# Feed-forward's second product in four steps with a wait each, and the constants of the plan set anew

## The edit

The second product becomes four steps, one per block of `hidden`, each of which waits for its own block; the bank is taken by the first and given back after the fourth, and a block of `hidden` may be overwritten once its own step is done. The constants of the plan take new values: leads and lengths, the order of some half samples in WOVEN, the filler threshold (0.45 to 0.72), the queue limits (9 and 9 to 2 and 3), AHEAD, and SOONER, which now also moves the rotation and the high halves ahead. The first narrow cross attention (L1c) takes its maxima over two banks at once, and a maximum waits for the low part of its own half of the channels only. Some durations that the plan assumes change, as does the address form of a GpSimd step whose condition adds no new steps. Hunks that set only assumed durations or that form are left out.

```diff
@@ -122,12 +122,13 @@
         self.of = self.j = self.first = None
 
 
-FIRST_SOONER = [0.0]
-LEAD = {"L0s": 31.0, "L0c": 9.0, "L1s": 15.5, "L1c": 13.5, "L2s": 28.5, "L2c": 9.0, "L3s": 20.0, "L3c": 11.5}
-LENGTH = {"L0s": 31.0, "L0c": 9.5, "L1s": 8.5, "L1c": 6.5, "L2s": 29.0, "L2c": 6.5, "L3s": 12.0, "L3c": 6.5}
-HALF_MAXIMA = ("L1c", "L1s", "L3c", "L3s")
+FIRST_SOONER = [0.0, -2.0]
+LOW_ON_POOL = 0
+LEAD = {"L0s": 31.0, "L0c": 12.5, "L1s": 13.5, "L1c": 18.0, "L2s": 28.5, "L2c": 9.5, "L3s": 18.5, "L3c": 11.0}
+LENGTH = {"L0s": 35.5, "L0c": 11.5, "L1s": 10.0, "L1c": 5.5, "L2s": 33.5, "L2c": 6.5, "L3s": 14.0, "L3c": 6.5}
+HALF_MAXIMA = ("L1s", "L3c", "L3s")
 HALF_SCORES = ()
-FF_LENGTH = [10.0, 17.0, 17.0, 12.0]
+FF_LENGTH = [9.0, 15.5, 17.5, 11.0]
 
 
 class Plan:
@@ -159,8 +160,8 @@
         return k
 
 
-WOVEN = ("c00 c01 c10 c11 c20 c21 c30 c31 n00 n01 n10 n11 n20 n21 n30 n31 k00 k01 k10 k11 k20 k21 k30 k31",
-         "c00 c01 c10 c11 c20 c21 c30 c31 n00 n01 n10 n11 n20 n21 n30 n31 k00 k01 k10 k11 k20 k21 k30 k31")
+WOVEN = ("c00 c01 c10 c11 c20 c21 c30 c31 n00 n01 n10 n11 n20 n21 n30 n31 k00 k01 k10 k11 k20 k30 k21 k31",
+         "c00 c10 c01 c11 c20 c21 c30 c31 n00 n01 n10 n11 n20 n21 n30 n31 k00 k01 k10 k11 k20 k21 k30 k31")
 
 
 def block_order():
...
@@ -576,9 +577,10 @@
     for k, (p, t) in enumerate(turns):
         key = tm + 0.85 * span * k / len(turns)
         for j in ((0, 1) if a.name in HALF_MAXIMA else (None,)):
-            fill = pl.add("max", "pe", key, mm, [*G.low, old2 and old2.parts], mode=mode, banks=2 if j is None else 1,
+            low = [x for x in G.low if x.p in (None, p)]
+            fill = pl.add("max", "pe", key, mm, [*low, old2 and old2.parts], mode=mode, banks=2 if j is None else 1,
                           G=G, p=p, t=t)
-            red = pl.add("reduce", "dve", key + 0.01, rd if j is None else 0.5 * rd + 37, [fill, old2 and old2.parts],
+            red = pl.add("reduce", "dve", key + 0.01, rd if j is None else 0.5 * rd + 30, [fill, old2 and old2.parts],
                          G=G, p=p, t=t)
             red.frees = [fill]
             fill.fill = red.fill = fill
...
@@ -770,7 +772,7 @@
         ups.append(up)
     for c in range(FC):
         up = ups[c]
-        act = pl.add("act", "act", key + 0.02 * c, 570, [up, pl.hidden_free, *(ups[:2] if c == 0 else [])], s=s)
+        act = pl.add("act", "act", key + 0.02 * c, 570, [up, pl.hidden_free[c], *(ups[:2] if c == 0 else [])], s=s)
         last = act
         if two:
             gate = pl.add("gate", "dve", key + 0.02 * c, 680, [act, up], s=s)
@@ -781,13 +783,16 @@
         up.c = act.c = c
         up.layer = act.layer = layer
         up.load, up.h = load, h
-        act.up, act.hold = up, pl.hidden_free
+        act.up, act.hold = up, pl.hidden_free[c]
         hidden.append(last)
-    down = pl.add("down", "pe", key + 1, 4 * 858, hidden, banks=1, s=s)
-    down.layer, down.hidden = layer, hidden
-    pl.hidden_free = down
+    downs = []
+    for c in range(FC):
+        down = pl.add("down", "pe", key + 1 + 0.01 * c, 858, [hidden[c], *downs[-1:]], banks=0 if c else 1, s=s)
+        downs.append(down)
+        down.layer, down.hidden, down.c, down.holder = layer, hidden[c], c, downs[0]
+    pl.hidden_free = downs
     st = pl.add("x_add", "dve", key + 1, 660, [down, pl.x[s]], s=s)
-    st.frees, st.fill, st.src, st.first, st.down, st.layer = [down], down, pl.x[s], True, True, layer
+    st.frees, st.fill, st.whole, st.src, st.first, st.down, st.layer = [downs[0]], downs[0], down, pl.x[s], True, True, layer
     pl.x[s] = st
 
 
@@ -798,14 +803,14 @@
 SAME = dict(pe=0, act=150, dve=120, pool=110)
 ENGINES = ("pe", "act", "dve", "pool", "sp")
 MARGIN, OTHER_ROWS, ROWS_ISSUE = 30, 0.0, 16
-AHEAD, SPARE = 25.0, 2
-SOONER = {"values": -4.7, "less": 21.1, "keep": -4.9}
+AHEAD, SPARE = 39.0, 2
+SOONER = {"values": -4.7, "less": 21.1, "keep": -1.9, "rotate": 4.2, "hi": 3.0}
 MOST_WAITING = {"max": 3, "scores": 2}
 SWITCH_NS, SWITCH_KEY, TABLE_NS = 95, 2.0, 1285
 LOOK_BACK, WARM_NS = 3400.0, 216.0
-LIVELY = 0.45
+LIVELY = 0.72
 QUEUED = ("max", "scores", "turn", "project", "spread", "v")
-MOST_QUEUED = {"act": 9, "dve": 9}
+MOST_QUEUED = {"act": 2, "dve": 3}
 FREEING = 0.0
 WAITED = 0.0
 FF_URGENT = 30.0
@@ -1655,12 +1660,11 @@
                             last = nc.tensor.matmul(banks[:, st.bank + b, :], weight, hs[:, st.s, :],
                                                     start=True, stop=True)
                     else:
-                        if fresh("pe", st.hidden[-1]):
-                            pe.wait_ge(*done(st.hidden[-1]))
+                        if fresh("pe", st.hidden):
+                            pe.wait_ge(*done(st.hidden))
                         name = {0: "L0ff2", 1: "L1w2", 2: "L2ff2", 3: "L3ff2"}[st.layer]
-                        for c in range(FC):
-                            last = nc.tensor.matmul(bank(st), w(name, c * P), hidden[:, c, :],
-                                                    start=c == 0, stop=c == FC - 1)
+                        last = nc.tensor.matmul(bank(st.holder), w(name, st.c * P), hidden[:, st.c, :],
+                                                start=st.c == 0, stop=st.c == FC - 1)
                     last.then_inc(sems[kind], 1)
 
 
@@ -2081,8 +2085,8 @@
                             dve.wait_ge(*done(st.h))
                         last = nc.vector.tensor_scalar(xs[:, st.s, :], xs[:, st.s, :], mod("L1gb_ca", st.s), None, ALU.add)
                     elif kind == "x_add":
-                        if fresh("dve", st.fill):
-                            dve.wait_ge(*done(st.fill))
+                        if fresh("dve", st.whole):
+                            dve.wait_ge(*done(st.whole))
                         if fresh("dve", st.src):
                             dve.wait_ge(*done(st.src))
                         x = xs[:, st.s, :]
...
```

More of the change, by code:

```diff
@@ L240, in split_wide @@
         hi = pl.add("hi", "act", key + 0.03, 70 + n * 0.95, [add, *hold], G=G, a=a, s=s)
-        if a.turned and cross_k is None:
-            lo = pl.add("lo_q", "pool", key + 0.04, 60 + n * 2.3, [hi, add], G=G, a=a, s=s)
+        if cross_k is None and (a.turned or G.n < LOW_ON_POOL):
+            lo = pl.add("lo_q", "pool", key + 0.04, 1115, [hi, add], G=G, a=a, s=s)
         else:
@@ L366, in setup_steps @@
     pl.vc_free = [pl.mod_set[2].last] * 2
-    pl.hidden_free = norm
+    pl.hidden_free = [norm] * FC
     pl.fold = fold
@@ L678, in turned_unit @@
     red.frees = []
-    less = pl.add("less", "dve", key + 0.02, 740, [red], G=G, p=p)
+    less = pl.add("less", "dve", key + 0.02, 706, [red], G=G, p=p)
     less.frees, less.fill, less.red = [red.fill], red.fill, red
@@ L683, in turned_unit @@
     inverse = pl.add("inverse", "dve", key + 0.05, 110, [total], G=G, p=p)
-    scale = pl.add("scale", "pool", key + 0.06, 1450, [inverse], G=G, p=p)
+    scale = pl.add("scale", "pool", key + 0.06, 1174, [inverse], G=G, p=p)
     turn = pl.add("turn", "pe", tt, 8 * 109, [scale], banks=2, G=G, p=p)
@@ L756, in project_out @@
     st = pl.add("x_add", "dve", key, 660, [out, old], G=G)
-    st.frees, st.fill, st.src, st.first, st.down = [out], out, old, g == 1, False
+    st.frees, st.fill, st.whole, st.src, st.first, st.down = [out], out, out, old, g == 1, False
     pl.x[s] = st
@@ L2143, in _ @@
                             pool.wait_ge(*done(st.hi))
-                        last = nc.gpsimd.tensor_tensor(q_home(a, st.unit, st.p, 1), rope_buf[:, st.r, 0, :],
-                                                       q_home(a, st.unit, st.p, 0), ALU.subtract)
+                        to, hi = (q_home(a, st.unit, st.p, x) if st.part == "q" else qk[:, st.unit + st.p, 2 + x, :]
+                                  for x in (1, 0))
+                        last = nc.gpsimd.tensor_tensor(to, rope_buf[:, st.r, 0, :], hi, ALU.subtract)
                     elif kind == "scale":
```

## The computation

```python
x = attn(modulate(ln(x)), modulate(ln(x))) + x   # softmax(q k^T * scale) v, then the output product
x = attn(modulate(ln(x)), context) + x
h = act(modulate(ln(x)) @ w1)                    # 128 -> 512, layers 1 and 2: times a second product
x = h @ w2 + x                                   # 512 -> 128
...                                              # layer 0: rope; biases and gates as the layer has them
```

## Baseline

| | |
|---|---|
| time, median of 3 runs | 2083.87 us (2083.23 to 2085.75) |
| profiled execution, time | 2089.43 us |
| profiled execution, span | 2087.6 us |
| mean granted TensorE clock | 0.979 |
| TensorE busy (PE) | 2013.4 us, 96% |
| TensorE weight loads (PEld) | 774.2 us, 37% |
| VectorE busy (DVE) | 1411.1 us, 68% |
| ScalarE busy (ACT) | 1223.5 us, 59% |
| GpSimd busy (POOL) | 752.6 us, 36% |
| chain that ended last | PE 78%, DVE 12%, ACT 6%, issue 3%, POOL 1% |
| fillers (L1430) | 57 matmuls, 0.38 us each |

### Its profile

One profiled execution on the slowest core, in us unless ns is written; L12 is line 12 of the kernel. 1 busy time (PEld: TensorE's weight loads), 2 busy tenths in 40 slices (PEclk: granted clock), 3 DMA queues, 4 the chain that ended last, 5 costly groups with the idle time before them and its releaser, 6 DMA issues.

```text
span 2087.6 us, 34222 instructions
## 1 busy us (share of the span) xinstructions
PE 2013.4 (96%) x14007; PEld 774.2 (37%) x14007; DVE 1411.1 (68%) x2231; ACT 1223.5 (59%) x1535; POOL 752.6 (36%) x464
## 2 busy tenths in 40 slices
PE   7999999999899999999999999999999999999998
PEld 3433333333445422223333333333335553222233
DVE  6787876775778789886564444554446567898763
ACT  3345444444467768777765444444456665677886
POOL 3476666656766400000003455444562120000010
PEclk8899999999899999999999999999999999999999
DMA  8000000000100020000000000000000000000000
GB/s 194 10 1 1 1 1 1 1 1 1 42 1 2 1 59 1 1 1 1 1 4 13 1 1 1 1 1 1 1 1 1 1 1 1 1 1 1 1 6 16
DMA packets 30268, 19.75 MB, mean 9 GB/s; under 512 B 21088, under 2 KB 27168, under 8 KB 29728
## 3 DMA queue, kind: packets, MB, share of 16 engines
q1 hardware_dynamic: 28992, 15.92, 3.1%
q10 hardware_dynamic: 1120, 1.64, 0.2%
HBM read 16.51 MB, written 1.05 MB: 8 GB/s over the span
## 4 chain that ended last, share of the span: by engine, by line
PE 78%; DVE 12%; ACT 6%; issue 3%; POOL 1%; DMA 0%; DVEq 0%; SPq 0%; ACTq 0%
PE banks L1602 13%; PE banks L1552 11%; PE banks L1579 10%; PE banks L1487 8%; DVE neg_max L2014 7%; PE banks L1637 5%; PE banks L1610 5%; PE banks L1655 4%; PE banks L1532 3%; PE banks L1662 3%; ACT probs L1825 3%; PE banks L1585 2%; PE banks L1560 2%; PE banks L1475 2%; PE banks L1470 2%
## 5 line engine op out<-in xcount | busy, mean ns | idle before, releaser
L2014 DVE TENSOR_REDUCE neg_max<-banks 128x1 f32<-128x512 f32 (+3 forms) x960 | 735.2, 804 | 248.3 <-PE banks L1552 246.7
L1825 ACT ACTIVATE probs<-banks 128x1024 f32<-128x1024 f32 (+1 forms) x576 | 572.8, 1025 | 300.8 <-PE banks L1585 225.1
L2160 POOL TENSOR_TENSOR probs<-probs 128x1024 f32<-128x1024 f32 x192 | 455.5, 2402 | 303.3 <-PE banks L1602 289.7
L1552 PE MATMUL banks<-qk 64*128 64x512 bf16 (+1 forms) x2048 | 345.1, 383 | 23.0 <-DVE neg_max L2014 16.1
L1579 PE MATMUL banks<-qk 64*128 64x512 bf16 (+1 forms) x2048 | 301.7, 382 | 6.1 <-ACT probs L1825 3.5
L2164 POOL TENSOR_TENSOR heads_out<-heads_out,recip 128x512 f32<-128x512 f32 x32 | 40.5, 1267 | 631.7 <-ACT recip L1841 631.7
L1602 PE MATMUL banks<-probs,vs 128*32 128x512 f32 x2048 | 246.2, 598 | 0.0
L1552 PEld LDWEIGHTS banks<-qk 64*128 64x128 bf16 (+1 forms) x2048 | 101.0, 94 | 264.3 <-DVE neg_max L2014 85.8
L2139 POOL TENSOR_TENSOR rope_buf<-rope_buf 128x512 f32<-128x512 f32 (+1 forms) x104 | 129.1, 1256 | 164.0 <-DVE rope_buf L1961 163.9
L1579 PEld LDWEIGHTS banks<-qk 64*128 64x128 bf16 (+1 forms) x2048 | 88.0, 93 | 228.1 <-issue 80.4
L1948 DVE TENSOR_TENSOR rope_buf<-banks,wide_cross 128x1024 f32<-128x1024 f32 x96 | 114.1, 1213 | 42.4 <-PE banks L1487 35.5
(11 more groups left out here) (179 smaller groups left out, 2704.0 us busy)
## 6 DMA issues: line engine op xcount, KB each, us to landing
wide_cross<-cross_in SPq DMA_DIRECT2D x2, 1536.0 KB, 7.3
region<-kept_in SPq DMA_DIRECT2D x2, 768.0 KB, 4.2
wide_self<-self_in SPq DMA_DIRECT2D x1, 1536.0 KB, 6.5
xs<-x_in SPq DMA_DIRECT2D x4, 256.0 KB, 9.3
wide_cross<-kept_in SPq DMA_DIRECT2D x2, 512.0 KB, 6.8
wide_self<-self_in SPq DMA_DIRECT2D x16, 64.0 KB, 7.2
wide_cross<-cross_in SPq DMA_DIRECT2D x16, 64.0 KB, 7.1
out<-xs SPq DMA_DIRECT2D x4, 256.0 KB, 2.5
```

The costliest lines, as they stand in the source:

```text
L1552: last = nc.tensor.matmul(to, q_side(G, st.p, ql)[rows, q * P:(q + 1) * P], k_side(G, st.p, kl)[rows, 0:nk], start=n == 0, stop=n == len(t ...
L1825: last = nc.scalar.activation(to, src, ACT.Exp, scale=a.scale)
L2014: last = nc.vector.tensor_reduce(to, src, AXIS_X, ALU.max, negate=True)
L2160: last = nc.gpsimd.tensor_tensor(so_far, so_far, probs[:, G.probs[st.p, st.t].slot, :, :], ALU.add)
```

## On the chip

The kernel needs nearly the same time, 0.41% more.

The changed kernel took 2097.93 us (median of 11 runs, 2088.17 to 2101.69) against 2085.75 us (2081.18 to 2096.61) for the kernel before on the same chips: ratio 1.0041, 95% interval 1.0022 to 1.0060. It is slower by 0.4%, outside the forecast range.

A forecast was written before the change was run, and what follows sets the result against it. TensorE was taken to bound the kernel, by 59 us idle and 39 us of low clock in five stretches. 2083.9 - 13 (clock) - 2 (four steps) - 4 (idle time) + 1 (held-up work) = 2068 us, between 2046 and 2089.

The forecast's parts named there:

- four-step product: Second feed-forward product: moves a start earlier, lets other work in between the blocks; 0 to 3 us gain, 2 in the sum.
- What bounds the kernel: Whole kernel: TensorE bounds it, by 59 us of idle time and 39 us of low clock in five stretches.
- Fillers, short queues and whole maxima: TensorE's clock and idle time: 13 us from clock, some 4 us from queues and maxima, minus 1 us for held-up work.
- The fillers: Where the plan finds TensorE empty: two or three hundred instead of 57 keep the clock up, returning 13 us.
- what fillers hold up: TensorE's order: added full-array matmuls delay real work, 1 us of loss.
- The idle term: TensorE idle 59 us in five stretches; fewer queued units and L1c's whole maxima should take some 4 us of it.
- The stated way to the other side: Short queues starve VectorE and ScalarE, fillers delay ready work: 25 us at 50 places, about 2096 us; slower given 0.18.

## Looking back

### Why the prediction was wrong

The forecast was 2068 us, 0.8% faster; the measured time was 2097.9 us, 0.4% slower than before. The sum behind the forecast is itself off by 2 us: 2083.9 - 13 - 2 - 4 + 1 is 2065.9, and 2068 is what it gives without the 2 us of the four-step product.

**What bounds the kernel** was read rightly. TensorE is busy for 96 or 97% of every profiled execution, and every variant's time can be read in its idle time, its busy time and its clock.

**The four-step product, priced at 0 to 3 us of gain, is the step that failed.** It was priced by the 1.6 us for which the product had waited, as if the rest of the order stayed. But the whole order is planned anew around the four steps. All new constants with the product left in one step took 2084.1 us, 0.2% under the kernel before and not distinguishable from it; the four steps added to them gave the 2097.9 us. Where 2 us of gain had been put, the runs show 13.9 us of loss.

**The rest of the sum failed by as much.** Fillers, short queues and whole maxima had been given 16 us of gain together (13 + 4 - 1). The new constants with the one-step product, which have all of these, gained 2 us at most (0.9981, not distinguishable from 1). So of the miss of 30 us about half lies in each.

**The main cause of the measured outcome is that the order, planned anew for the four steps and the new constants, came out longer.** With all fillers taken out and nothing else moved, the changed kernel took 2115.6 us and the kernel before 2106.9 us, both at a median clock of 0.967 (in single executions at just that clock 2115.3 and 2115.9 us against 2105.8 and 2107.0 us): the changed order is some 9 us longer by itself. Its 196 fillers then bring 18 us and the 57 of before 21 us, which adds 4 us; together that is the measured loss of 12 us. With the fillers in, the comparison at one clock says the same (0.984: 2096.1 to 2099.6 us against 2081.3 to 2085.9 us).

**What the four steps do to that order.** With the new constants and the one-step product the order is longer too at a like clock (2092.3 us at 0.985, one execution, against 2081.3 to 2085.9 us for the kernel before at 0.984), but it is granted 0.990 at the median, and that pays for it. With the four steps the median is 0.984. At the same clock these two kernels are only 1 to 3 us apart (0.989: 2088.2 against 2086.8 to 2087.1 us; 0.985: 2095.0 against 2092.3 us), so most of the 13.9 us is clock. Their profiled executions (2079.8 and 2094.3 us) have clocks of 0.993 and 0.984, which is 18.9 us more of full-speed time lost (one less the clock, times the span: 14.6 and 33.5 us). TensorE is busy for 21.9 us more, 9.3 us of it fillers (50.6 and 59.9 us), and idle for 7.4 us less (64.7 and 57.3 us). Of the 18.9 us some 7 lie in the first 100 us, where less idle time makes up for them: both kernels start their first second product at 601 us. The other 12 lie behind it, in the main in the stretches at 800 and 1900 us, and so does the whole difference in time.

**The block waits themselves work.** With the order kept and the first step made to wait for the last block, the kernel took 2116.0 us, 18 us more, and the product's waits rose from 2.5 to 41.3 us. The gain is real only against an order that places the product so early. An order planned for the one-step product has other work there and waits 0.9 us, so the finer steps traded one full schedule for another.

**The direction is not a property of the four steps.** With the new constants but the old filler threshold, they made the kernel faster, 2090.4 us against 2101.2 us, and there the clock has little part in it: at the same clock of 0.981 it is 2089.2 against 2097.7 and 2098.7 us. The steps alone on the old constants cost 24 us, 2110.1 us against 2085.9 us, some 10 of them at the same clock (0.975: 2107.9 to 2108.8 us against 2099.0 us in one execution). One constant alone, the threshold on the old constants, cost 1.0%. Every edit lets the planner make another order, and the seven orders measured lie from 0.998 to 1.011 of the old time. Why one order is shorter or keeps the clock up and the next does not was not isolated.

**The fillers: direction right, size wrong.** The clock rose by less than forecast: from 0.979 to 0.984 in the profiled executions, which is 10 us where 13 had been expected, but only from 0.982 to 0.984 by the medians, some 4 us. For what fillers hold up 1 us had been set aside; their busy time rose by 41.4 us, of which 16.9 us at most stand where TensorE had been idle. Tried in place, no fillers at all cost 18 us (2115.6 us), 57 of them gave back 14 (2102.0 us), and the other 139 the last 4. The forecast had counted the added ones as 12 us.

**The idle term** moved further than forecast, 17 us rather than some 6, but fillers stand in it: idle time filled by fillers shortens nothing. The whole maxima of the first narrow cross attention did what was expected on VectorE: that group and the half maxima together took 102.9 us where they had taken 106.6. What they and the shorter queues did to TensorE's idle time was not tried by itself.

**The stated way to the other side** gave 2096 us, by short queues and by fillers that stand before real work. The time is near by luck. In place the fillers save more than they cost, and what the 139 further ones hold up is 3 to 5 us rather than 25: at the same clock of 0.982 the changed order took 2099.5 and 2100.8 us with all 196 and 2096.3 us with 57 of them (one execution). The queue limits were not tried by themselves, so their part is open.

### What to carry to other kernels

Where a program plans the order, the price of an edit is not the wait that it removes: the plan around it changes, here by 0.2 to 1.1% for a single edit, as much as the largest term of the sum. Ask the planner first: before any run its own length was 2061.9 us for the kernel before and 2068.4 us for the changed one, the right direction, and the seven planned kernels took 20 to 35 us more than their own lengths. That is a warning and no forecast: the shortest plan, 2055.0 us (new constants, old threshold, four steps), took 2090.4 us. Test such an edit twice, with the order frozen and with the order made anew, and cross it with the constants it comes with; here that showed a real 18 us gain that the planner had by other means. Compare two kernels also in executions with the same granted clock, as that tells a longer order from a lower clock. And when fillers go from 57 to 196, count what the last hundred bring: 57 of them, evenly spread, brought three quarters of the gain.

### What the runs showed of the hardware

- The same program, same order, varies with the clock that it is granted: the changed kernel's eleven executions run from 2088.17 us at a mean clock of 0.989 to 2101.69 us at 0.980. (The Trainium skill, page "TensorE: Matmul & The Clock Gate", section "Part 1: The HAM clock gate (the "warmup" mystery)", says that one kernel shows different numbers of slow matmuls at its start from run to run. The mean clocks here differ from run to run too; in which stretches they differ is not shown.) By the two ends of these eleven, 0.001 of mean clock goes with about 1.5 us, which is an estimate.
- VectorE's low halves of layer 0 took longer in the changed kernel. The group of 64 subtractions, 128x512 from SBUF, went from 66.0 us (mean 1052 ns) to 80.4 us (mean 1276 ns), with single ones of 0.67 us and of 2.86 us in the same trace, though VectorE reports them as busy time:

```profile
L1982 DVE TENSOR_TENSOR qk<-rope_buf,qk x64: 674/693/2857, 24.0 to 469.6; 128x512 bf16<-128x512 f32 x64
```

  Two of them took 1.28 us in a stretch in which GpSimd did nothing, and two took 3.86 us beside GpSimd's additions:

```profile
126.79 1.28 DVE L1982 TENSOR_TENSOR qk<-rope_buf,qk 128x512 bf16<-128x512 f32 x2
...
137.96 3.86 DVE L1982 TENSOR_TENSOR qk<-rope_buf,qk 128x512 bf16<-128x512 f32 x2 [0.35 <-ACT qk L1757]
138.45 7.89 POOL L2165 TENSOR_TENSOR probs<-probs 128x1024 f32<-128x1024 f32 x3
```

  (The Trainium skill, "Trainium Architecture — The Big Picture", section "What this means for kernel authors", says that VectorE and GpSimd share one port pair under an exclusive lock; that GpSimd's additions held it here fits the long ones and was not tested.) The kernel with the one-step product and the new constants has the same 80.4 us and is as fast as before, so this alone does not make a kernel slower than before.
